# Whole-row GpSimd multiplications in place of halves in the first attention's softmax division

## What was changed

In `divide` the two multiplications of 128 x 256, one for each half of the keys, become one of 128 x 512. In `ctx_divide` the two multiplications of 128 x 308 (four blocks of queries x 77, one for each head) become one of 128 x 616 that covers both heads. The factors, the buffers, the waits, the order of the parts and the points at which `dp` and `dc` are raised stay as they are. The number of these instructions falls from 512 to 256 and from 64 to 32.

```diff
                     pool.wait_ge(dn, UNITS * bt + i + 1)
-                    for lo in (0, S // 2):
-                        t = p0[i % 4][:, j, lo:lo + S // 2]
-                        product = handle.tensor_tensor(t, t, rden[:, u % 2, j, q:q + 1].to_broadcast([P, S // 2]), ALU.mult)
-                    product.then_inc(dp, 1)
+                    handle.tensor_tensor(p0[i % 4][:, j, :], p0[i % 4][:, j, :], rden[:, u % 2, j, q:q + 1].to_broadcast([P, S]), ALU.mult).then_inc(dp, 1)
                 if name == "ctx_divide":
                     pool.wait_ge(dn, QT * (NP0 * bt + i + 1))
-                    for j in range(2):
-                        rows = c_p_raw.rearrange("p (n r t) -> p n r t", n=4, t=C)[:, i % 2 * 2 + j, :, :]
-                        product = handle.tensor_tensor(rows, rows, rden[:, i % 2, j, :].unsqueeze(2).to_broadcast([P, QT, C]), ALU.mult)
-                    product.then_inc(dc, 1)
+                    rows = c_p_raw.rearrange("p (n r t) -> p n r t", n=2, t=C)[:, i % 2, :, :]
+                    handle.tensor_tensor(rows, rows, rden[:, i % 2, :, :].rearrange("p j q -> p (j q)").unsqueeze(2).to_broadcast([P, 2 * QT, C]),
+                                         ALU.mult).then_inc(dc, 1)
```

## The computation

```
# _L0_xcond_ref: x = the context (77 rows), latents = layernorm(x) (512 rows)
kv_in = jnp.concatenate((x, lat), axis=-2)
...
logits = jnp.einsum('bhqd,bhkd->bhqk', q * attn_scale, k * attn_scale)
w = jax.nn.softmax(logits.astype(jnp.float32), axis=-1).astype(logits.dtype)
out = jnp.einsum('bhqk,bhkd->bhqd', w, v)
```

## The kernel as it stood

| what | value |
|---|---|
| time, median of 3 runs | 2593.66 us (2592.97 to 2602.0) |
| the profiled execution's own time | 2592.97 us |
| its span in the profile | 2590.8 us |
| busy over the span: PE, DVE, ACT, POOL | 2389.0, 1994.2, 1787.3, 1119.4 us |
| from 170 to 320 us: PE, DVE, ACT, POOL busy | 141.85, 122.12, 102.22, 84.89 of 150 us |
| from 320 to 430 us: PE, DVE, ACT, POOL busy | 107.75, 82.25, 76.04, 62.37 of 110 us |
| from 670 to 1000 us: PE busy, mean granted clock | 279.41 of 330 us, 0.85 of full speed |

### Profiler output for the unedited kernel

How to read it: one execution, slowest core, us unless ns; L and a number is a source line. 1 busy time by engine, 2 the same in 40 slices (tenths; PEclk the granted TensorE clock), 3 DMA queues, 4 the chain that set the end, 5 groups by cost and what they waited for, 6 DMA issues and landing times.

```text
span 2590.8 us, 44237 instructions
## 1 busy us (share of the span) xinstructions
PE 2389.0 (92%) x15754; PEld 1014.6 (39%) x15754; DVE 1994.2 (77%) x4111; ACT 1787.3 (69%) x3603; POOL 1119.4 (43%) x1630
## 2 busy tenths in 40 slices
PE   6999998999878899999999999999999999999878
PEld 3445454454512233333333333333333333333335
DVE  6778969778687778888887888888878888877433
ACT  4767667667325577777777777777877777777743
POOL 3655646556632244444443344434444444332322
PEclk9999999999869899999999999999999999999988
DMA  2000000000321122222222122212222222220000
GB/s 77 1 1 1 1 1 1 1 27 1 82 52 28 47 70 58 62 61 58 75 60 57 52 70 58 56 45 66 58 64 58 58 75 61 63 56 21 22 25 13
DMA packets 108564, 112.94 MB, mean 44 GB/s; under 512 B 15809, under 2 KB 96951, under 8 KB 107319
## 3 DMA queue, kind: packets, MB, share of 16 engines
q1 hardware_dynamic: 108345, 110.12, 15.5%
HBM read 14.80 MB, written 1.05 MB: 6 GB/s over the span
## 4 chain that ended last, share of the span: by engine, by line
PE 52%; DVE 27%; POOL 7%; ACT 5%; issue 4%; DMA 3%; SPq 2%; DVEq 0%; POOLq 0%; ACTq 0%
DVE A L1585 9%; PE psum L1110 8%; PE psum L1093 6%; PE psum L1081 5%; PE psum L1203 4%; PE psum L1210 3%; DVE A L1607 3%; PE psum L1016 3%; DVE nm L1453 3%; PE psum L991 3%; PE psum L906 3%; DMA A<-A 2%; PE psum L982 2%; PE psum L1175 2%; ACT A L1802 2%
## 5 line engine op out<-in xcount | busy, mean ns | idle before, releaser
L1585 DVE TENSOR_REDUCE A<-psum 128x1 f32<-128x512 f32 x1536 | 993.4, 683 | 204.5 <-PE psum L1093 200.1
L1802 ACT ACTIVATE A<-psum 128x512 f32<-128x512 f32 x1536 | 820.2, 600 | 272.2 <-PE psum L1081 140.0
L1093 PE MATMUL psum<-A 64*128 64x512 bf16 x1536 | 486.2, 394 | 50.5 <-DVE A L1585 36.1
L1081 PE MATMUL psum<-A 64*128 64x512 bf16 x1536 | 416.9, 386 | 19.3 <-ACT A L1802 12.7
L1110 PE MATMUL psum<-A 128*9 128x512 f32 (+1 forms) x3072 | 406.3, 607 | 1.0 <-ACT A L1811 0.2
L1949 POOL TENSOR_TENSOR A<-A,rden 128x256 f32<-128x256 f32 x512 | 302.2, 623 | 203.5 <-DVE rden L1470 203.5
L1093 PEld LDWEIGHTS psum<-A 64*128 64x128 bf16 x1536 | 124.9, 95 | 376.1 <-DVE A L1585 334.4
L1982 POOL TENSOR_TENSOR A<-A 128x512 f32<-128x512 f32 (+1 forms) x78 | 96.7, 1240 | 300.7 <-DMA A<-A 295.7
L1832 ACT ACTIVATE A<-psum 77x512 f32<-77x512 f32 x384 | 203.9, 594 | 32.5 <-PE psum L1165 30.2
L1743 ACT ACTIVATE A<-psum,nm 128x512 f32<-128x512 f32 x256 | 175.4, 685 | 62.0 <-DVE nm L1456 61.5
L1081 PEld LDWEIGHTS psum<-A 64*128 64x128 bf16 x1536 | 106.0, 94 | 249.5 <-ACT A L1802 101.6
(11 more groups left out here) (211 smaller groups left out, 3864.7 us busy)
## 6 DMA issues: line engine op xcount, KB each, us to landing
A<-A SPq DMA_DIRECT2D x456, 128.0 KB, 2.4
A<-A SPq DMA_DIRECT2D x336, 64.0 KB, 2.0
A<-zero SPq DMA_DIRECT2D x51, 128.0 KB, 2.3
wl<-in_wl SPq DMA_DIRECT2D x6, 1024.0 KB, 5.2
A<-A SPq DMA_DIRECT2D x36, 78.0 KB, 2.1
A<-in_nT SPq DMA_DIRECT2D x1, 1664.0 KB, 7.0
A<-in_w SPq DMA_DIRECT2D x2, 512.0 KB, 7.1
A<-in_w SPq DMA_DIRECT2D x1, 1024.0 KB, 6.0
```

The costliest lines, as they stand in the source:

```text
L1081: handle.matmul(bank(b), k_st[bt][lo:lo + ROW, h // 2, k * P:(k + 1) * P], q_st[m % 3][lo:lo + ROW, h // 2, :], start=True, stop=True).the ...
L1093: handle.matmul(bank(b), q_st[m % 3][lo:lo + ROW, pair, q * P:(q + 1) * P], k_st[bt][lo:lo + ROW, pair, :], start=True, stop=True).then_in ...
L1585: handle.tensor_reduce(nm[:, pair // 4, q, j, pair % 4:pair % 4 + 1], bank(3 + j), AX.X, ALU.max, negate=True).then_inc(mx, 1)
L1802: handle.activation(pT[:, block % 2, i % GROUP, :], bank(ring_of["scores", m, i]), ACT.Exp, scale=HD1 ** -0.5).then_inc(ex, 1)
```

## Measured

Slower: a run takes 0.55% more time than it did.

The changed kernel took 2611.37 us (median of 6 runs, 2606.86 to 2623.82) against 2596.07 us for the kernel before (6 runs, 2592.97 to 2605.15). The ratio is 1.0055, with a 95% interval of 1.0032 to 1.0079. One execution of a kernel of the experiments (halves, with the minimum as a reduction) took 8287.59 us and is left out of its ratio.

The account below looks back on a forecast made before the run. TensorE was taken to set the pace, with only 57 waits for GpSimd's divisions on the path: 57 x 0.12 = 7 us at most, half expected, so 2590 us, 0.14% less. Range 2580 to 2598 us.

Parts of the forecast that it names:

- Cost of the whole row: GpSimd's merged multiplications: 1.04 us per score row, about 0.12 us less per division; 1.25 us for the context, 0.11 us less.
- GpSimd's throughput bounds nothing: Between 39 and 669 us TensorE sets the pace; GpSimd, busy little more than half the time, idles 203.5 us on reciprocals.
- What counts of GpSimd is the latency from reciprocal to transpose, and nothing else: TensorE's transposes waited for the division 57 times, 42.5 us in all; only these waits lie on the path.
- The sum of the forecast: 57 waits each ending 0.12 us earlier, 7 us at most; half expected, nothing in later stages, giving 2590 us.
- A gain of 3 to 4 us from earlier transposes: Half of the at most 7 us from TensorE's 57 waits, as VectorE and ScalarE hold the next scores and buffers.
- The strongest way to the other side: GpSimd's whole row costs 1.27 us, each of 57 waits grows 0.12 us, kernel about 2601 us; slower by over 0.5%: chance 0.05.
- A cycle through VectorE: Shorter divisions would have to let loose this cycle for a larger gain, up to some 15 us; rows show none.

## Afterwards

### Why the prediction was wrong

The main cause: merging the 512 half-row multiplications into 256 whole rows made GpSimd's single instruction longer (0.6 to 1.04 us), and VectorE's tiny minimum of two SBUF operands, which stands before each unit's exponentials, waits until the GpSimd instruction that is running has ended. The 128 minima took 63.7 us instead of 44.2 us, and the end of the stage moved from 685.1 to 704.6 us in the profiled executions, also 19.5 us. With that minimum taken by a reduction over one buffer, the changed kernel took 2586.45 us, 0.9972 of the kernel before (0.9957 to 0.9988), though its multiplications were as long. That the two figures are equal to 0.1 us is partly chance: by the estimate below, the clock held some 4.5 us of the stage's growth, and the medians lie 15.3 us apart.

- **Cost of the whole row: right.** The forecast was 1.04 us for a row and 1.25 us for the context's. Measured were a median of 1.041 us and 1.217 us. GpSimd's busy time fell by 39.4 us, where 34 us were forecast: the halves were priced at 577 ns from one stretch back to back, and their mean over the kernel was 623 ns.
- **GpSimd's throughput bounds nothing: right.** All that it saved became idle time: its waits for the reciprocals rose from 203.5 and 57.9 us to 253.8 and 65.4 us.
- **What counts of GpSimd is the latency from reciprocal to transpose, and nothing else: wrong, and the step that failed.** It took GpSimd for an engine that acts on others only through its semaphores. The length of one of its instructions also acts on VectorE, which depends on nothing that this multiplication makes: the minimum works on other buffers and waits for no semaphore of GpSimd, but all 67 of over 0.2 us ended less than 0.03 us after the end of a GpSimd instruction. The sum of the forecast had no term for that, where the runs showed about 15 us, and the unchanged kernel had the sign of it: a mean of 345 ns for an operation on 2 elements whose median was 164 ns, and 60 of 128 over 0.2 us.
- **A gain of 3 to 4 us from earlier transposes: not seen.** In the changed kernel the weight loads of the transposes waited more for the division, 47.3 us against 42.5 us. With the minimum as a reduction in both, they waited less with whole rows, as forecast, but the stage ended at 679.2 us, against 679.1 us with halves. The rows of the same weight loads, 40 to 665 us, with halves and then with whole rows, show where the 8.9 us went: idle time before them that ended with nothing that the profile shows ("issue") grew by 9.7 us.

```profile
PEld psum L991 <- issue: 61.6, 134, 0.9
PEld psum L991 <- POOL A L1949: 41.8, 55, 2.4
```

```profile
PEld psum L991 <- issue: 71.3, 147, 0.9
PEld psum L991 <- POOL A L1947: 32.9, 40, 2.2
```

- **The strongest way to the other side: right in sign, wrong in mechanism.** A whole row of 1.27 us was named, with 2601 us. The row kept to 1.04 us; the kernel took 2611.37 us, and the range ended at 2598 us. A cycle through VectorE was named only as what a larger gain would need, with the remark that the rows show none; the loss came through VectorE.
- **The clock is not the main cause.** The granted clock after was 0.97 between 40 and 170 and between 320 and 430 us, where it had been 1.00, and TensorE's busy time over the span rose by 6.8 us. But with whole rows for the scores alone both stretches were at 1.00, one at 0.98 lay between them, and the stage still ended at 703.5 us. These two kernels started the minimum of one unit at the same 325.84 us; then the changed kernel alone had the lower clock for 6.8 us, and its next unit's minimum started 3.0 us later than the other's. In the stage the changed kernel had two such stretches (a granted clock of 0.53 between 45.5 and 52.8 us, 0.52 between 325.5 and 332.6 us), the kernel before one of 3.4 us (0.88 between 559 and 573 us), so the clock held some 2 x 3.0 - 1.5 = 4.5 us of the 19.5 us, an estimate, and the hold about 15 us. Whether the hold itself brings the clock down is not shown.

The size depends on the moment as well as on the length. After a reciprocal GpSimd starts two divisions in a row, and VectorE needs 1.2 us for the next maximum before it comes to the minimum. With whole rows that is less than 0.1 us after the second division has begun, so a minimum is often held for nearly all of it: 0.98 us. Beside halves of the scores none took over 0.61 us. The number of minima over 0.8 us rose from 3 to 32, three of each beside the multiplication of 128 x 2048. Merging only the context's 64 multiplications, which come once for four units, left the minima at 365 ns on average and the time at 0.9990 of before (0.9967 to 1.0013); merging only those of the scores brought all of the loss, 1.0081 (1.0057 to 1.0105).

The Trainium skill, page "SBUF — State Buffer", section "Who interferes with whom", states this rule: VectorE and GpSimd share a pair of SBUF ports, an instruction of VectorE with two SBUF inputs contends with a GpSimd instruction that reads SBUF, and whoever comes second is blocked for the whole of the other's instruction. The traces agree: the two-input minimum was held for up to 0.98 us by the whole rows and ended with them. By the same section a reduction never contends on this chip; here too the trace agrees, with at most 159 ns in 128 reductions.

The hold was not free before either. The minimum as a reduction, in the kernel with halves, gave 0.9967 (0.9947 to 0.9986). It took 24.1 us off the minima but 6.0 us off the stage. Part of the hold moved to the addition of the denominators, which has two operands in SBUF as well and took 9.8 us longer. That leaves 14.3 us for 6.0 us of the stage, while the added 19.5 us of holding cost about 15 us: the hold of the kernel before seems to have fallen mostly into slack and the added part not, which was not tested further.

### What to carry to other kernels

Before an instruction of GpSimd is made longer, look at the short VectorE instructions that run beside it, above all those with two operands in SBUF: a mean far over the median (here 345 against 164 ns) says that something holds them, and what a hold can cost is at most the length of one GpSimd instruction. Merging instructions on an engine that has time to spare gains little and can cost another engine more. If such a small operation stands in a loop that bounds the kernel, give it a form with one SBUF input, as the reduction over one buffer here (44.2 to 20.1 us for 128 of them); with it, halves and whole rows took the same time within 2 us. Look then at the next operation with two SBUF inputs, as the hold can move there (here from 24.0 to 33.8 us for 128 additions).

### What the runs showed of the hardware

- A VectorE operation on 2 elements in each partition with two operands in SBUF took 0.16 us alone and up to 0.98 us beside a GpSimd multiplication of 1.04 us, up to 3.29 us beside one of 4.5 us.
- A reduction over 4 elements in its place took 0.156 to 0.159 us in all 128 cases beside the same multiplications.
- A stretch of 6.8 us at the lower clock (0.52 granted over 7.1 us) set the stage back by 3.0 us.
- One GpSimd multiplication of 128 x 512 in place of two of 128 x 256 saved only about 0.1 us: 1.04 us against 1.15 us back to back.
